# Two-layer decoder on one core: the second part of the attention's row maxima is turned, copied and put back in the block of the maxima instead of in the block of the scores

### What does this kernel compute?

```python
scores = jnp.einsum('bhqd,bhkd->bhqk', Q, K) / jnp.sqrt(jnp.float32(D_K))
attn = jax.nn.softmax(scores, axis=-1)
out = jnp.einsum('bhqk,bhkd->bhqd', attn, V)
...
q, k, v = jnp.split(qkv, 3, axis=-1)
...
scores = jnp.where(causal, scores, jnp.float32(-1e+30))
p = jax.nn.softmax(scores, axis=-1)
y = jnp.einsum('bhqk,bkhd->bqhd', p, v).reshape(B, T, C)
```

### What was edited?

The class `MaxRows`, which held the three steps, is removed, and its steps become local functions of `maxima`. Part 1 is turned, copied and put back at the end of the block of the maxima. PE waits for all reductions (and, where causal, for the join of near and far maxima), turns into bank 0 and on; DVE copies; SyncE issues the four DMAs ahead of the end of the block. The block still waits only for the landing of part 0; part 1 is awaited, as before, ahead of the scores of the second half. The waits of the score block on the copy go, and `negmax` lives only in the first block.

```diff
@@ attention @@
-    negmax = k.sb("negmax", [P, len(jobs), T // P, H], ctx=ctx)
-    later = MaxRows(k, jobs, negmax, rows, [k.sig(f"max_in{n}") for n in range(2)])
-    maxima(k, jobs, nk, causal, prob, negmax, later, ctx)
-    rows_turned, rows_copied = k.sig("rows_turned"), k.sig("rows_copied")
-    ROWS_TO = 8 - later.banks
+    maxima(k, jobs, nk, causal, prob, rows, ctx)
...
-                if opens and 6 + n == ROWS_TO:
-                    pe.wait_ge(rows_copied.sem, rows_copied.at(1))
...
-            if later.banks == 2:
-                later.turn(pe, 1, ROWS_TO).then_inc(rows_turned.sem, 1)
             scores(0)
-            if later.banks == 1:
-                later.turn(pe, 1, ROWS_TO).then_inc(rows_turned.sem, 1)
...
-            dve.wait_ge(rows_turned.sem, rows_turned.at(1))
-            later.copy(dve, 1, ROWS_TO).then_inc(rows_copied.sem, 1)
...
-            sp.wait_ge(rows_copied.sem, rows_copied.at(1))
-            later.put_rows(sp, 1)
...
@@ maxima @@
-def maxima(k, jobs, nk, causal, prob, negmax, later, ctx):
+def maxima(k, jobs, nk, causal, prob, rows, ctx):
...
+        negmax = k.sb("negmax", [P, NJ, TILES, H], ctx=c2)
         far = k.sb("negmax_far", [P, NJ, TILES, H], ctx=c2)
...
+            def turn_rows(part, bank):
+                for n in range(PART):
+                    at = part * PART + n
+                    mm = pe.transpose(ps[0:H, bank + n // 4, n % 4 * P:(n % 4 + 1) * P],
+                                      negmax[:, at // TILES, at % TILES, :], k.ident[:])
+                mm.then_inc(turned.sem, 1)
+
             for f, fill in enumerate(fills):
                 if fill is None:
                     pe.wait_ge(maxed.sem, maxed.at(f - 1))
-                    later.turn(pe, 0, STRIPS * (f % 2)).then_inc(turned.sem, 1)
+                    turn_rows(0, STRIPS * (f % 2))
                     continue
...
+            pe.wait_ge(maxed.sem, maxed.at(NF))
+            if WIDE:
+                pe.wait_ge(joined.sem, joined.at(1))
+            turn_rows(1, 0)
...
+            def copy_rows(part, bank, signal):
+                at = slice(part * PART * P, (part + 1) * PART * P)
+                dve.wait_ge(turned.sem, turned.at(part + 1))
+                dve.tensor_copy(rows[:].rearrange("p e t -> p (e t)")[:, at],
+                                ps[0:H, bank:bank + PART // 4, :].rearrange("p a b -> p (a b)"))\
+                    .then_inc(signal.sem, 1)
...
+            copy_rows(1, 0, copied)
...
+            def put_rows(part):
+                e, cols = part * PART // TILES, slice(part * PART % TILES * P, (part * PART % TILES + PART) * P)
+                for group in range(H // 4):
+                    c, par = divmod(group, 2)
+                    first = 16 * (1 - par)
+                    sp.dma_start(jobs[e].qx[first:P:32, par, c, cols], rows[4 * group:4 * group + 4, e, cols])\
+                      .then_inc(max_in[part].sem, 16)
+
             sp.wait_ge(maxed.sem, maxed.at(early + 1))
-            later.put_rows(sp, 0)
+            put_rows(0)
+            sp.wait_ge(copied.sem, copied.at(1))
+            put_rows(1)
             sp.wait_ge(max_in[0].sem, max_in[0].at(16 * H // 4))
```

More of the change, by code:

```diff
@@ L1805, in attention @@
     max_in.passed(16 * H // 4)
-    rows_turned.passed(1)
-    rows_copied.passed(1)
     score.passed(4 * NS)
@@ L1908, in maxima @@
     masked_act, masked_dve, v_spread = k.sig("masked_act"), k.sig("masked_dve"), k.sig("v_spread")
-    scored, maxed, turned, joined = k.sig("scored"), k.sig("maxed"), k.sig("turned"), k.sig("max_joined")
-    max_in = later.max_in
+    scored, maxed, turned, copied = k.sig("scored"), k.sig("maxed"), k.sig("turned"), k.sig("max_copied")
+    joined, max_in = k.sig("max_joined"), [k.sig(f"max_in{n}") for n in range(2)]
     WIDE = [t for t in range(TILES) if (t + 1) * P > W] if causal else []
@@ L1989, in _ @@
                    .then_inc(masked_dve.sem, 1)
+            def copy_rows(part, bank, signal):
[4 more added lines that the diff above has]
+                    .then_inc(signal.sem, 1)
             for f, fill in enumerate(fills):
                 if fill is None:
-                    dve.wait_ge(turned.sem, turned.at(1))
-                    later.copy(dve, 0, STRIPS * (f % 2)).then_inc(maxed.sem, 1)
+                    copy_rows(0, STRIPS * (f % 2), maxed)
                     continue
@@ L2020, in maxima @@
     joined.passed(1 if WIDE else 0)
-    turned.passed(1)
+    turned.passed(2)
+    copied.passed(1)
     max_in[0].passed(16 * H // 4)
```

### What does the profiler show before the change?

One profiled execution on the slowest core, in us unless ns is written; L12 is line 12 of the kernel. 1 busy time (PEld: TensorE's weight loads), 2 busy tenths in 40 slices (PEclk: granted clock), 3 DMA queues, 4 the chain that ended last, 5 costly groups with the idle time before them and its releaser, 6 DMA issues. The chain is left out here.

```text
span 2698.3 us, 38746 instructions
## 1 busy us (share of the span) xinstructions
PE 2284.6 (85%) x12428; PEld 1181.5 (44%) x12429; DVE 1965.5 (73%) x1849; ACT 1825.2 (68%) x2850; POOL 1315.5 (49%) x517
## 2 busy tenths in 40 slices
PE   6788888888898888888888996789879979998989
PEld 2444444444434444444443533322423355555547
DVE  6899999999978999999998567752681312225654
ACT  5999999999969999999997353137207611112256
POOL 2099998999924999989998110000000031010010
PEclk8899999999999999999999888889979979999999
DMA  2510001000015000010000030001001330011000
GB/s 96 138 39 27 27 24 43 28 27 27 20 74 139 28 25 26 28 44 27 25 26 21 11 95 33 2 21 33 13 1 37 125 152 22 21 67 36 8 3 32
DMA packets 58297, 112.66 MB, mean 42 GB/s; under 512 B 13251, under 2 KB 19267, under 8 KB 57168
## 3 DMA queue, kind: packets, MB, share of 16 engines
q1 hardware_dynamic: 49408, 98.24, 11.5%
q0 software_dynamic: 8784, 13.03, 1.6%
HBM read 84.97 MB, written 25.97 MB: 41 GB/s over the span
## 5 line engine op out<-in xcount | busy, mean ns | idle before, releaser
L1487 POOL TENSOR_TENSOR hs<-hs,c_bc 128x2048 f32<-128x2048 f32 x256 | 1166.3, 4556 | 62.5 <-DVE hs L1538 47.1
L1538 DVE TENSOR_TENSOR_SCAN hs<-decays,ps 128x512 f32<-128x512 f32 x512 | 610.8, 1215 | 28.8 <-ACT decays L1501 13.8
L1538 DVE TENSOR_TENSOR_SCAN hs<-decays,carry,ps 128x512 f32<-128x512 f32 x512 | 621.5, 1269 | 7.5 <-PE ps L1565 6.5
L1573 PE MATMUL ps<-hs,sel 128*64 128x512 f32 x2048 | 497.3, 606 | 15.2 <-POOL hs L1487 14.9
L1565 PE MATMUL ps<-ident,dbu_even 128*128 128x128 f32 x2048 | 296.1, 284 | 97.4 <-DVE hs L1538 63.9
L1565 PE MATMUL ps<-ident,dbu_odd 128*128 128x128 f32 x2048 | 294.4, 283 | 92.9 <-DVE hs L1538 61.5
L1501 ACT ACTIVATE decays<-delta_far,A 128x512 f32<-128x512 f32 x512 | 360.6, 718 | 9.1 <-DVE hs L1538 9.0
L1501 ACT ACTIVATE decays<-delta_near,A 128x512 f32<-128x512 f32 x512 | 359.0, 713 | 1.6 <-DVE hs L1538 1.5
L1509 ACT ACTIVATE dbu_odd<-du_turned,b_turned 128x512 f32<-128x512 f32 x512 | 359.7, 715 | 0.0
L1509 ACT ACTIVATE dbu_even<-du_turned,b_turned 128x512 f32<-128x512 f32 x496 | 348.4, 715 | 0.0
L1565 PEld LDWEIGHTS ps<-ident,dbu_even 128*128 128x128 f32 x2048 | 221.1, 142 | 247.1 <-DVE hs L1538 192.6
(11 more groups left out here) (323 smaller groups left out, 2727.7 us busy)
## 6 DMA issues: line engine op xcount, KB each, us to landing
c_bc<-c_rows SPq DMA_DIRECT2D x256, 128.0 KB, 2.8
o_rows<-osb SPq DMA_DIRECT2D x26, 256.0 KB
u_rows<-u SPq DMA_DIRECT2D x4, 1024.0 KB, 4.4
d_rows<-delta SPq DMA_DIRECT2D x4, 1024.0 KB, 4.2
delta_near<-d_rows SPq DMA_DIRECT2D x4, 1024.0 KB, 9.9
hs<-u_rows SPq DMA_DIRECT2D x4, 1024.0 KB, 6.5
delta_far<-d_rows SPq DMA_DIRECT2D x4, 1024.0 KB, 13.1
w_down<-in_expert_proj SPq DMA_DIRECT2D x1, 4096.0 KB, 38.7
```

Source lines behind the costliest of these rows:

```text
L1487: pool.tensor_tensor(x, x, spread(c_bc[:, g, :], 4), ALU.mult).then_inc(weighed.sem, 1)
L1538: dve.tensor_tensor_scan(hs[:, quad % RING, n, :], decays[:, s % RING, :], ps[:, DBU + s % RING, :], carry[:, at(i * GB, g), blk] if q els ...
L1573: mm = pe.matmul(ps[lo:lo + DB, ACC + quad % 2 * 2 + j // 2, :], k.sel2[:, :], hs[:, quad % RING, j, :], start=False, stop=False, skip_gro ...
```

### How fast was the old version?

| | |
|---|---|
| time, median of 3 (lowest, highest) | 2700.11 us (2697.71, 2707.25) |
| profiled execution: time, span | 2700.11 us, 2698.3 us |
| mean granted clock of TensorE | 0.959 of full speed |
| busy share PE, DVE, ACT, POOL | 85%, 73%, 68%, 49% |
| row maxima (DVE reductions into negmax, L2001) | 138.8 us, 70 of them |
| exponentials (ACT, L1751) | 176.0 us, 224 of them |
| issues of the maxima's rows on SyncE (L1898) | 24, median 501 ns |

### What was predicted before the run?

At three boundaries from maxima to scores the engines run one after another, so added work is paid in full: 12.0 us serial plus 1.5 clock, 13.5 over 2700.1, is 2713.6; predicted 2713.0 us, range 2705.0 to 2719.0.

### Did it help?

The kernel now needs 0.67% more time.

The changed kernel took 2719.95 us (median of 6 runs, 2717.33 to 2721.47), the kernel before 2701.71 us (6 runs, 2695.95 to 2707.25). The ratio is 1.0067 with a 95% interval of 1.0052 to 1.0083: slower by 18.2 us.

The account below looks back on a forecast made before the run.

Parts of the forecast that it names:

- Slower, by the serial path: Three boundaries from maxima to scores: turn, copy, issues and handovers paid in full, 12.0 us in sum; slower 0.77.
- The block's end waits for SyncE's issues: End of the maxima block: SyncE must reach it too, so its four issues add 2.13 us at each attention.
- The strongest counter-case of the prediction: Maxima block's end doesn't wait for SyncE's issues, or they overlap: three times 2.13 us fall out, 2707 us; same 0.20.
- The clock term: Start of each score pass: after PE's longer idling the clock warms later, 0.5 us each time, 1.5 in all.
- What is removed from the score pass gives nothing back: Score passes: turn, copy and issues removed there were off its path, so no time is gained.

Follow-up runs that it names:

- the three other kernels with a longer pause: Changed kernel with only SyncE's issues put back: 2710.38 us; kernel before with the change in causal attentions alone: 2717.49 us; in the cross attention alone: 2706.54 us.

### Why was the prediction wrong in size and right in its way?

The main cause of the slowdown: at three boundaries between blocks, work that ran beside the scores now runs ahead of them with nothing beside it. From the last reduction of the maxima to the first scores the three boundaries took 3.28 us in sum before and 15.86 after, in two traces of each: 12.6 us of the 18.2. Putting only the four DMA issues back behind the block's end took 9.6 us off the time. The second cause is TensorE's clock, which comes up later in the score passes: they grew by 6.4 us in the first pair of traces and 3.9 in the second, and without a wait of another kind (below) by 4.5 and 3.9. These two make some 17 us; what is left of the 18.2 is the balance of stages that the change leaves alone, some longer and some shorter. The kernel before took 2701.71 us, 1.6 over the 2700.1 that the prediction started from.

**Slower, by the serial path: right.** The prediction said that turn, copy and issues would be paid in full, 12.0 us: 3.6 in the cross attention and 4.2 in each causal one. The boundaries grew by 4.00, 4.10 and 4.48, together 12.6; a fit of time against mean granted clock over 71 runs of six kernels puts the part at equal clock at 12.3 ± 1.1, a rough split, since a longer pause at the low clock lowers the mean by itself. The second causal boundary in the second trace of the changed kernel shows the rungs, turn 1.01, copy 0.68, issues 2.12:

```profile
2037.84 1.01 PE L1917 MATMUL ps<-ident,negmax 128*16 128x128 f32 x4 [3.28 <-DVE negmax L1978]
2038.89 0.68 DVE L1959 COPY max_rows<-ps 16x512 f32<-16x512 f32 x1 [1.20 <-PE ps L1917]
2039.60 2.12 SPq L1989 DMA_DIRECT2D qx<-max_rows  x4
```

The three make 3.81 of the 4.48 us; handovers took the other 0.67, where the prediction had 0.3. At the first causal boundary the turn still ran at the high clock, 0.60 us, and hid that.

**The block's end waits for SyncE's issues: right.** The strongest counter-case of the prediction was that it doesn't, for 2707 us. With only the issues put back behind the block's end the kernel took 2710.4 us instead of 2720.0, and the boundaries shrank by 7.85 us in sum, more than the three times 2.12 us of the issues: some 0.5 us at each boundary goes to the handover to SyncE and from it. The Trainium skill, "Perfetto Trace Analysis", section "DMA Instruction — HWDGE (DVE, Sync)", says that the window shown for such an instruction holds its wait for and use of the descriptor generator and that the data's move isn't in it. The trace agrees: in the cross attention the four windows end at 1573.29 us, and from 1574.08 on, with the scores already running, 16 GB/s still move:

```profile
1574.08:1574.60 0.52, 0.52 (x4) 0.35 (x8) 0.52 (x3) 0.52 (x1) 0.00 (x0) 0.50 0.08 16
```

The program doesn't wait for that landing there: what is paid at the block's end is the issue, not the transfer.

**The clock term: the step that failed.** The prediction granted 1.5 us for the later warming, 0.5 for each attention. The score passes grew from 244.8 to 251.2 us in the first pair of traces and from 245.3 to 249.2 in the second. With the 1.9 us named below taken off the first pair, that is 4.5 and 3.9 us where 1.5 was forecast. The fit puts 5.7 us on the clock, of which up to 2.9 may be the pauses themselves. In the cross attention the change left three groups of scores and one of sums at the low clock in both traces, 2.00 and 1.93 us instead of 1.10 and 1.06; in the kernel before one group was slow in one trace and two in the other. The fourth group of scores started 10.04 us after the first with the change and 7.59 and 8.87 without it, so 1.2 to 2.5 us are lost there. That pass grew from 41.67 to 46.01 us in the first pair, but 1.9 us of this is no clock: it arises at the last copies, where a reciprocal waits for its DMA, and the second trace (44.12, against 42.94 before) doesn't have it.

In the two causal attentions the clock came up 5.84 and 4.81 us after the first scores before, and 6.98 and 8.12 us after. The prediction's estimate counted a second group of scores and the first sums and gave the two together 0.5 us, less than one slow group costs: in the trace of the kernel before the first scores of the cross attention took 2.00 us and the next 1.10.

The test of the clock against another wait: with idle TensorE filled by products that nobody reads, and the boundaries nearly as long (15.40 us against 15.86), the first scores took 1.10 us, the score passes 240.2 us in the trace of the fastest run, and the kernel 2711.2 us in the median, 8.8 us less than the changed kernel. What the prediction may have missed in kind: in the kernel before, the turn and the first scores ran back to back behind the block's end, just before the clock came up; after the change a pause of 3.65 to 4.19 us lies between the turn and the scores. This last is a reading of the traces and wasn't tried by itself; it fits that with the issues put back, and the pause down to 1.04 to 1.57 us, the score passes still took 249.7 us. At the second causal boundary the granted clock is 0.50 in all of 2044.2 to 2057.38 us. The Trainium skill, "TensorE: Matmul & The Clock Gate", section "What's actually happening", says that the throttled state is the default and activity releases it; the trace agrees: the clock is at 0.50 behind the pause, and at 1.00 in the first 4.5 us of the cross attention's scores when the pause was filled.

**"What is removed from the score pass gives nothing back": right as far as seen.** No score pass of a changed attention was shorter than before unless TensorE was kept busy; whether part of that gain (240.2 against 244.8 us) is the removed work, and not the clock alone, wasn't separated.

**What stays open.** Besides these two terms, traces of the changed kernel differ in stages whose code is the same. The three passes of the maxima took 209.5 and 209.1 us before and 213.6 and 216.8 after; the prediction put these stages at nothing. They took 213.5 to 215.8 us in the three other kernels with a longer pause, also where the causal attentions themselves were left as before, and 209.8 us with the pauses filled. The windows of the first causal one, in the kernel before and in the second trace of the changed kernel, have the longer time at the lower clock:

```profile
1696.96:1787.38 90.42, 65.92 (x516) 26.94 (x516) 80.58 (x39) 0.00 (x0) 5.75 (x5) 0.85 0.00 1
```

```profile
1701.66:1796.70 95.04, 73.35 (x516) 29.15 (x516) 81.13 (x39) 0.00 (x0) 5.76 (x5) 0.77 0.00 1
```

The same 516 product instructions and 39 vector instructions take 4.6 us longer at a mean clock of 0.77 instead of 0.85. That all five traces with a longer, unfilled pause have long maxima passes speaks for an effect of the change; how it would come about, and whether so few traces show more than drift, these runs don't settle; the stage behind the attentions was 8.7 and 2.3 us shorter in the same traces, and the stage ahead of them drifted by 7 us without any change. Single runs of the kernel before lie anywhere from 2692.4 to 2718.5 us, slower where the mean clock is lower. The change in the causal attentions alone cost 16.5 us, though their boundaries grew by 9.0 only; the fit has 10.2 direct and 5.4 by the clock, and the rest of that miss is open.

### What carries over to other kernels?

Work placed ahead of a block's end costs its whole chain, DMA issues on the queue engine included (four issues: 2.12 us and some 0.5 us of handover), though nobody waits for the data; behind the block's end the same issues cost nothing that the traces show (score passes 249.7 us, against 249.2 and 251.2). Add to every pause of TensorE that a change makes or lengthens the slow groups behind it, counted from rows at both clock levels (here 0.9 us for each group of scores), not a flat half microsecond, and count how many are slow in more than one trace: the kernel before had one in one trace and two in the other. A few unread products in an unavoidable pause can be worth as much as shortening it: 8.8 us here, against 9.6 for taking the issues out. Neither brought the kernel back to the time before (ratios 1.0033 and 1.0031).

### What did the runs show of the hardware that was not expected?

- The time of a run goes with its mean granted clock, which leaves little of the spread between runs: in 71 runs 1.36 us for each 0.001, with 2.5 us left over. The kernel before had 2692.4 us at 0.966 and 2718.5 us at 0.949.
- In the stage of the experts ScalarE's first copy began at 2204.23 us though the product that it reads had ended at 2191.74, with no releaser in the trace but "remote":

```profile
2182.52 9.22 PE L2462 MATMUL ps<-lands,rows_then_linear 128*128 128x128 f32 x64 [4.93 <-DVE lands L2575]
2204.23 0.38 ACT L2535 ACTIVATE x_turned<-ps 128x256 f32<-128x256 f32 x1 [26.29 <-remote]
```

  In the first trace of the changed kernel the same copy followed its product at once:

```profile
2219.80 0.38 ACT L2519 ACTIVATE x_turned<-ps 128x256 f32<-128x256 f32 x1 [13.86 <-PE ps L2446]
```

  Its second trace had the wait again (24.9 us), and so had the five other traces (22.0 to 27.6 us of idle time), so it doesn't belong to one of the kernels. From the last copy of sums to this copy it was 67.7 us without the wait and 81.8 in the first trace of the kernel before, which is more than the 8.7 us by which that trace's last stretch was shorter. What holds ScalarE there wasn't tried.
